# Splitting one weight transfer and the projection by queries/keys and values, and splitting GpSimd and thinning steps, in a two-layer kernel on eight cores

**Trace summary.** One profiled execution on the slowest core, in us unless ns is written; L12 is line 12 of the kernel. 1 busy time (PEld: TensorE's weight loads), 2 busy tenths in 40 slices (PEclk: granted clock), 3 DMA queues, 4 the chain that ended last, 5 costly groups with the idle time before them and its releaser, 6 DMA issues.

```text
span 197.3 us, 3449 instructions; the slowest of 8 cores (194.2 to 197.3 us)
## 1 busy us (share of the span) xinstructions
PE 165.9 (84%) x1206; PEld 128.7 (65%) x1206; DVE 129.9 (66%) x345; ACT 102.8 (52%) x204; POOL 77.5 (39%) x89
## 2 busy tenths in 40 slices
PE   1208999789988897899999889799999988878894
PEld 0106998758764454466876677699698777663793
DVE  1257597979654895683586497738990579996020
ACT  3130647863567731848498660533758579730520
POOL 5131451500798999349972701240049500001000
PEclk9999987999699999999999999999999999579999
DMA  6899970060000500000030830000000000000000
GB/s 174 220 365 313 347 242 5 0 213 2 5 1 14 203 2 2 3 2 3 1 107 3 292 133 3 0 0 0 2 3 0 2 3 0 0 0 0 3 0 27
DMA packets 3248, 13.29 MB, mean 67 GB/s; under 512 B 384, under 2 KB 672, under 8 KB 2848
## 3 DMA queue, kind: packets, MB, share of 16 engines
q1 hardware_dynamic: 3232, 13.08, 20.4%
HBM read 12.91 MB, written 0.13 MB: 66 GB/s over the span
## 4 chain that ended last, share of the span: by engine, by line
PE 46%; issue 21%; DVE 16%; DMA 5%; ACT 5%; POOL 4%; SPq 2%; POOLq 0%; DVEq 0%; ACTq 0%
PE pv_bank L1272 5%; PE pv_bank L1222 5%; PE bank L1103 5%; DMA cst<-in_consts 4%; PE bank L1205 4%; PE bank L1295 4%; PE bank L1163 4%; PE bank L1179 4%; PE bank L1104 3%; PE bank L1105 3%; ACT PT L708 2%; DVE mx L937 2%; PE bank L1183 2%; POOL att L500 2%; PE bank L1272 2%
## 5 line engine op out<-in xcount | busy, mean ns | idle before, releaser
L937 DVE TENSOR_REDUCE mx<-bank 128x1 f32<-128x384 f32 (+3 forms) x44 | 25.5, 634 | 12.5 <-PE bank L1183 12.4
L708 ACT ACTIVATE PT<-bank 128x512 f32<-128x512 f32 x40 | 20.9, 603 | 11.0 <-PE bank L1205 11.0
L507 POOL TENSOR_TENSOR ln_rs<-ln_ve,ln_half 128x2 f32<-128x2 f32 (+1 forms) x7 | 4.7, 676 | 47.6 <-DVE ln_ve L828 47.5
L1103 PE MATMUL bank<-h_hi,gua_hi 128*128 128x256 f32 x64 | 19.1, 299 | 1.4 <-DVE h_lo L848 1.4
L1104 PE MATMUL bank<-h_lo,gua_hi 128*128 128x256 f32 x64 | 18.1, 282 | 0.0
L1105 PE MATMUL bank<-h_hi,gua_lo 128*128 128x256 f32 x64 | 18.0, 282 | 0.0
L721 ACT ACTIVATE sg<-bank 128x256 f32<-128x256 f32 x20 | 7.5, 385 | 15.5 <-PE bank L1105 10.2
L602 ACT ACT_TABLE_LOAD x11 | 14.1, 1283 | 1.0 <-PEq L1450 0.8
L1103 PEld LDWEIGHTS bank<-h_hi,gua_hi 128*128 128x128 f32 x64 | 12.2, 190 | 3.2 <-issue 2.4
L651 ACT ACTIVATE hf<-bank,modT 128x256 f32<-128x256 f32 (+1 forms) x10 | 5.1, 545 | 17.2 <-PE bank L1129 14.8
L1103 PE MATMUL bank<-wq_hi,h_hi 128*128 128x512 f32 (+1 forms) x16 | 7.6, 473 | 7.6 <-DVE h_lo L848 7.6
(11 more groups left out here) (173 smaller groups left out, 438.5 us busy)
## 6 DMA issues: line engine op xcount, KB each, us to landing
wmod_s<-in_wmod SPq DMA_DIRECT2D x3, 768.0 KB, 12.4
raw<-in_wgu SPq DMA_DIRECT2D x4, 512.0 KB, 16.8
gub<-in_wgu SPq DMA_DIRECT2D x1, 2048.0 KB, 9.3
wdn_s<-in_wdn SPq DMA_DIRECT2D x1, 1024.0 KB, 20.4
w2a<-in_w2t SPq DMA_DIRECT2D x1, 1024.0 KB, 5.2
wq_raw<-in_wqkv SPq DMA_DIRECT2D x2, 384.0 KB, 7.3
wmodT_s<-in_wmodT SPq DMA_DIRECT2D x1, 512.0 KB, 5.1
woutp_s<-in_woutp SPq DMA_DIRECT2D x1, 512.0 KB, 3.5
```

The costliest lines, as they stand in the source:

```text
L708: last = a.activation(PT[:, slot, s], ps("st", b, g, u, s)[:], ACT.Exp)
L937: last = v.tensor_reduce(mx[:, group(b, g), t, 2 * i + s:2 * (i + n) - 1 + s:2], ps("mx", b, g, u, s)[:, 0:n * w].rearrange("p (j k) -> p ...
L1103: mm(dst, a_hi, b_hi, start=first, stop=False)
```

**Old kernel.**

| what | value |
|---|---|
| median of the timed runs | 199.58 us |
| the profiled execution: its time, span of the slowest core | 198.98 us, 197.3 us |
| spans of the eight cores | 194.2 to 197.3 us |
| busy PE, DVE, ACT, POOL | 165.9, 129.9, 102.8, 77.5 us |
| chain that ended last: PE, issue, DVE, DMA, ACT, POOL | 46%, 21%, 16%, 5%, 5%, 4% |
| stage 0 to 10 us: PE busy, DMA share | 1.80 us, 0.76 |
| stage 10 to 20 us: PE busy, DMA share | 4.35 us, 1.02 |
| stage 20 to 34 us: PE busy, granted clock | 13.98 us, 0.88 |
| stage 52 to 78 us: POOL busy, of 26 us | 24.54 us |
| load of the second half's input rows (256 KB) | issued at 3.11 us, landed 8.8 us later |

**Reference program.**

```python
h = _layernorm(x, axis=-1) * (1 + ca) + sa
# attention of layer 0: 512 rows, 256 wide, 16 heads of 16
qkv = jnp.einsum('bnh,hm->bnm', h, w_qkv)          # w_qkv: 256 x 768
q, k, v = jnp.split(qkv, 3, axis=-1)
q = rmsnorm(q, q_gamma); k = rmsnorm(k, k_gamma)
q = q * cos + rotate_half(q) * sin
k = k * cos + rotate_half(k) * sin
attn = softmax(mask(q @ k.T / np.sqrt(HD)))
x = x + ga * (attn @ v) @ w_out
# feed-forward of layer 0: 256 -> 1024 -> 256
h = _layernorm(x, axis=-1) * (1 + cb) + sb
h = jax.nn.silu(h @ w_gate) * (h @ w_up)
g = h.reshape(B, S, I // 4, 4)
_, idx = jax.lax.top_k(jnp.abs(g), 2)              # thinning: 2 of 4 are kept
x = x + gb * ((g * mask_of(idx)).reshape(B, S, I) @ w_down)
# layer 1: convolution, gates and a scan, then silu(h W1) * (h W3), Hadamard transform, W2
```

**Change tried.**

- The weights of queries, keys and values come in two transfers by columns (queries and keys 512 KB, then the second half's input rows, the constants, and the values' 256 KB) instead of two by rows of 384 KB each with constants and input rows behind them. The high part of the values' weights is one ScalarE step of its own, `wv_high`, placed behind `silu_row` and ahead of `ln_out`.
- `qkv_mm` becomes `qk_mm` and `v_mm`, `qkv_out` becomes `qk_out` and `v_out`, each with its own signal, next to each other in the list. GpSimd's `rotate` and VectorE's `rms_cos` wait for `qk_out` alone; `pv_mm` waits for `v_out`.
- Every GpSimd step of two or four operations (`split`, `w2_mix`, `scale_out`) becomes as many steps of one operation, in the same order, with waits and a signal each.
- `absolute` becomes two steps of two chunks; `sparsify` part 3 is cut into parts 3 and 4 (two multiplications each), and `down_mm` of the feed-forward block waits for them per pair of chunks, with the tiles as the inner loop.
- The order of steps on each engine stays otherwise the same.

```diff
-silu_c; ln_root 0 0; silu_T; ln_stats 0 0; tri; ln_norm 0 0; wq_high 0; mod_out 0 0 0; ln_T 0 0 0; ln_T 0 0 1; qkv_mm
-0; qkv_mm 1; wq_high 1; silu_row; wq_rest 0; wq_rest 1; wq_low 0; ln_lo 0 0 0; ln_lo 0 0 1; ln_T 0 1 0; ln_root 0 1;
...
+silu_c; ln_root 0 0; silu_T; ln_stats 0 0; tri; ln_norm 0 0; wq_high 0; mod_out 0 0 0; ln_T 0 0 0; ln_T 0 0 1; qk_mm
+0; v_mm 0; qk_mm 1; v_mm 1; wq_high 1; silu_row; wv_high; wq_rest 0; wq_rest 1; wq_low 0; ln_lo 0 0 0; ln_lo 0 0 1;
...
             load("wmodT", wmodT_s[:], wmodT)
-            for c in range(DC):
-                load(f"wqkv{c}", wq_raw[:, c], wqkv[:, c])
+            load("wqk", wq_raw[:, :, 0:2 * D], wqkv[:, :, 0:2 * D])
+            load("x1", first[:, H_END + TPH * D:], x1)
             load("consts", cst[:], consts)
-            load("x1", first[:, H_END + TPH * D:], x1)
+            load("wv", wq_raw[:, :, 2 * D:], wqkv[:, :, 2 * D:])
...
             def rotate(t):
 
-                pool.wait_ge(*done("qkv_out", t))
+                pool.wait_ge(*done("qk_out", t))
                 pool.wait_ge(*done("tables"))
...
-                for o in range(0, 4 * D, 2 * D):
-                    cols = slice(o, o + 2 * D)
-                    last = g.tensor_tensor(lo[:, cols], whole[:, cols], hi[:, cols].bitcast(F32), ALU.subtract)
-                last.then_inc(split_low, 1)
+                cols = slice(2 * D * part, 2 * D * part + 2 * D)
+                g.tensor_tensor(lo[:, cols], whole[:, cols], hi[:, cols].bitcast(F32), ALU.subtract).then_inc(sig["split_rest"], 1)
...
-            def scale_out(n):
+            def scale_out(n, j):
 
                 pool.wait_ge(*done("gates_out", n // 2))
                 pool.wait_ge(came[("wout", "wdn", "woutp", "w2")[n]], 16)
...
             def wq_high(c):
-                act.wait_ge(came[f"wqkv{c}"], 16)
-                a.copy(wq_hi[:, c], wq_raw[:, c]).then_inc(sig["wq_high"], 1)
+                act.wait_ge(came["wqk"], 16)
+                a.copy(wq_hi[:, c, 0:2 * D], wq_raw[:, c, 0:2 * D]).then_inc(sig["wq_high"], 1)
+
+            def wv_high():
+                act.wait_ge(came["wv"], 16)
+                a.copy(wq_hi[:, :, 2 * D:], wq_raw[:, :, 2 * D:]).then_inc(sig["wv_high"], 1)
...
-            def qkv_out(t):
-                act.wait_ge(*done("qkv_mm", t))
...
+            def qk_out(t):
+                act.wait_ge(*done("qk_mm", t))
+                qk = ps("qk_mm", t)[:]
                 a.activation(rr[:, t].rearrange("p a h d -> p (a h d)"), qk, ACT.Square)
-                a.copy(qn[:, t].rearrange("p a h d -> p (a h d)"), qk)
-                a.copy(vp[:, t, :, 0:HD], ps("v", t)[:, 0:D].rearrange("p (h d) -> p h d", d=HD)).then_inc(sig["qkv_out"], 1)
+                a.copy(qn[:, t].rearrange("p a h d -> p (a h d)"), qk).then_inc(sig["qk_out"], 1)
+
+            def v_out(t):
+                act.wait_ge(*done("v_mm", t))
+                act.wait_ge(pool_ready, POOL_READY)
+                a.copy(vp[:, t, :, 0:HD], ps("v_mm", t)[:, 0:D].rearrange("p (h d) -> p h d", d=HD)).then_inc(sig["v_out"], 1)
...
-            def absolute(b, q):
-                act.wait_ge(*done("hidden", 1, b, 4 * q + 3))
-                if nth[("absolute", b, q)] > 1:
-                    act.wait_ge(sig["sparsify"], 4 * (nth[("absolute", b, q)] - 1))
-                a.activation(ab[:], H[:, 4 * q:4 * q + 4], ACT.Abs).then_inc(sig["absolute"], 1)
+            def absolute(b, q, i):
+                act.wait_ge(*done("hidden", 1, b, 4 * q + 2 * i + 1))
+                if (b, q) != (0, 0):
+                    act.wait_ge(*done("sparsify", b if q else b - 1, 0 if q else 1, 1))
+                f = 4 * q + 2 * i
+                a.activation(ab[:, 2 * i:2 * i + 2], H[:, f:f + 2], ACT.Abs).then_inc(sig["absolute"], 1)
...
+            def qk_mm(t):
+                ts = slice(P * t, P * t + P)
+                claim(pe, "qk_mm", t)
...
+                last.then_inc(sig["qk_mm"], 1)
+
+            def v_mm(t):
+                ts = slice(P * t, P * t + P)
+                claim(pe, "v_mm", t)
...
+                last.then_inc(sig["v_mm"], 1)
...
                 pe.wait_ge(*done("causal" if c >= TPH * b else "exp", b, g, u))
+                pe.wait_ge(*done("v_out", c))
...
-                for t in tiles:
-                    for j in here:
-                        if n == 2:
-                            pe.wait_ge(*done(("skip", "gated")[part], j - half * part))
-                        if n == 3 and j % 2 == 0:
-                            pe.wait_ge(*done("hidden", 3, b, j // 2))
-                        act_t, w = srcs[j]
+                for j in here:
+                    if n == 1 and j % 2 == 0:
+                        pe.wait_ge(*done("sparsify", b, part, 3 + j % 4 // 2))
...
+                    act_t, w = srcs[j]
+                    for t in tiles:
                         last = mm(ps("y", n, b)[:, D * t:D * t + D], act_t[:, P * t:P * t + P], w,
```

More of the change, by code:

```diff
@@ L110 @@
[L110 to L119, removed]
@@ L125 @@
[L125 to L134, removed]
@@ L135 @@
[L135 to L154, removed]
@@ new lines @@
+v_out 1; pad_rows 2; ln_out 0 1 0; mod_mm 1 1 0; mod_mm 0 1 0; mod_mm 1 0 1; rms_mean 0; rms_exp 0; ln_out 0 1 1;
+qk_high 0; rope 1; rms_root 0; qk_high 1; ln_lo 0 1 0; ln_lo 0 1 1; mod_mm 0 0 1; qk_mm 2; v_mm 2; qk_out 2; v_out 2;
+rms_scale 0; qk_mm 3; v_mm 3; pad_rows 3; qk_out 3; v_out 3; rms_scale 1; qk_low 0; heads_out 0 0; heads_out 0 1;
+heads_out 0 2; heads_T 0 0; heads_out 0 4; heads_T 0 1; heads_T 0 2; heads_T 0 4; heads_T 0 5; heads_out 0 5; rms_exp
+1; mod_out 1 1 0; qk_low 1; mod_out 1 0 1; mod_out 0 0 1; mod_out 0 1 0; rms_cos 2; rms_cos 3; rms_mean 1; rope 2;
@@ new lines @@
+rope 3; scale_out 1 0; scale_out 1 1; scale_out 1 2; scale_out 1 3; rms_root 1; rms_scale 2; rms_scale 3; mod_mm 1 0
+0; heads_out 0 3; heads_out 0 6; split 0 0; split_rest 0 0 0; split_rest 0 0 1; heads_T 0 6; heads_T 0 3; warm 0;
+causal 0 0 0; rowmax 0 0 0; max_mm 0 0 0; causal 0 0 1; heads_T 0 7; max_mm 0 0 1; max_mm 0 0 2; causal 0 0 2; warm 1;
+mod_mm 0 1 1; mod_out 1 0 0; max_mm 0 1 0; qk_low 2; mod_mm 1 1 1; gates_T 0; max_T 0 0; max_mm 0 1 1; rowmax 0 0 1;
+rowmax 0 0 2; qk_high 2; heads_T 1 4; qk_high 3; heads_T 1 0; mod_out 0 1 1; qk_low 3; heads_T 1 5; heads_T 1 1;
@@ new lines @@
+pv_mm 0 0 0; exp 0 0 0; exp 0 0 1; pv_out 0 1; rowmax 1 0 6; max_mm 1 0 2; exp 0 0 2; rowmax 1 0 7; causal 0 1 1;
+causal 0 1 2; gates_out 1; exp 0 1 0; exp 0 1 1; heads_out 1 3; normalise 0 1; pv_mm 0 0 1; pv_mm 0 0 2; score_mm 0 1
+2; exp 0 1 2; max_mm 1 0 3; max_mm 1 0 4; max_mm 1 0 5; heads_out 1 6; heads_out 1 7; split 0 1; split_rest 0 1 0;
+split_rest 0 1 1; pv_mm 0 1 0; out_T 0 0; split 0 2; split_rest 0 2 0; split_rest 0 2 1; scale_out 0 0; split 0 3;
+split_rest 0 3 0; split_rest 0 3 1; pv_mm 0 1 1; pv_mm 0 1 2; max_mm 1 0 6; max_mm 1 0 7; out_T 0 1; normalise 0 0;
@@ new lines @@
+neg_out 1 0; warm 2; max_T 1 0; rowmax 1 1 1; att_out 0; max_mm 1 1 1; att_T 0; down_mm 0 0 0; exp 1 0 0; exp 1 0 1;
+exp 1 0 2; w2_mix 0 0 0; w2_mix 0 0 1; ln_root 1 0; causal 1 0 4; residual 0 0; score_mm 1 0 0; score_mm 1 0 1; w2_mix
+0 1 0; w2_mix 0 1 1; w2_mix 1 0 0; w2_mix 1 0 1; causal 1 0 5; ln_stats 1 0; causal 1 0 6; ln_norm 1 0; rowmax 1 1 2;
+rowmax 1 1 3; warm 3; ln_lo 1 0 0; ln_lo 1 0 1; score_mm 1 0 2; exp 1 0 3; rowmax 1 1 4; rowmax 1 1 5; ln_out 1 0 0;
+pv_mm 1 0 0; max_mm 1 1 2; score_mm 1 0 3; ln_T 1 0 0; ln_out 1 0 1; exp 1 0 4; exp 1 0 5; rowmax 1 1 6; max_mm 1 1 3;
@@ new lines @@
+ln_T 1 0 1; pv_mm 1 0 1; exp 1 0 6; score_mm 1 0 4; pv_mm 1 0 2; rowmax 1 1 7; max_mm 1 1 4; max_mm 1 1 5; gu_mm 1 0
+0; silu 1 0 0; split 1 0; split_rest 1 0 0; split_rest 1 0 1; silu 1 0 1; silu 1 0 2; score_mm 1 0 5; silu 1 0 3;
+score_mm 1 0 6; gu_mm 1 0 1; max_mm 1 1 6; max_mm 1 1 7; pv_mm 1 0 3; pv_mm 1 0 4; gu_mm 1 0 2; max_T 1 1; gu_mm 1 0
+3; absolute 0 0 0; absolute 0 0 1; exp 1 1 0; pv_mm 1 0 5; pv_mm 1 0 6; w2_mix 1 1 0; w2_mix 1 1 1; gu_mm 1 0 4;
+w2_mix 2 0 0; w2_mix 2 0 1; score_mm 1 1 0; score_mm 1 1 1; gu_mm 1 0 5; score_mm 1 1 2; hidden 1 0 0; hidden 1 0 1;
@@ new lines @@
+neg_out 1 1; causal 1 1 4; pv_mm 1 1 0; hidden 1 0 2; hidden 1 0 3; sparsify 0 0 0; pv_out 1 0; score_mm 1 1 3; pv_mm
+1 1 1; causal 1 1 5; causal 1 1 6; score_mm 1 1 4; gu_mm 1 0 6; sparsify 0 0 1; sparsify 0 0 2; w2_mix 2 1 0; w2_mix 2
+1 1; score_mm 1 1 5; score_mm 1 1 6; exp 1 1 1; sparsify 0 0 3; sparsify 0 0 4; pv_mm 1 1 2; pv_mm 1 1 3; pv_mm 1 1 4;
+gu_mm 1 0 7; pv_mm 1 1 5; out_T 1 0; exp 1 1 2; exp 1 1 3; pv_mm 1 1 6; exp 1 1 4; exp 1 1 5; exp 1 1 6; hidden 1 0 4;
+hidden 1 0 5; pv_out 1 1; hidden 1 0 6; silu 1 0 4; hidden 1 0 7; normalise 1 0; normalise 1 1; silu 1 0 5; silu 1 0
@@ new lines @@
+6; sparsify 0 1 0; sparsify 0 1 1; out_T 1 1; down_mm 1 0 0; silu 1 0 7; absolute 0 1 0; absolute 0 1 1; sparsify 0 1
+2; sparsify 0 1 3; sparsify 0 1 4; residual 0 1; att_T 1; down_mm 0 1 0; down_mm 1 0 1; ln_T 1 1 0; ln_stats 1 1; ln_T
```

(65 more changed lines are left out.)

71 lines of the change are left out of this document (32 added, 39 removed).

**Estimate beforehand.** The prediction took TensorE as bound by a serial front in the first 20 us and nearly full after; -1.1 - 0.6 - 0.5 + 0.3 = -1.9 us, from 199.58 to 197.7 us, range 195.2 to 199.8 us.

**Outcome.** Change in run time: -0.77%.

| | before | after |
|---|---|---|
| median of 9 timed runs | 198.83 us | 197.12 us |
| ratio after / before | | 0.9923, 95% interval 0.9896 to 0.9950 |
| profiled execution: time, span of its slowest core | 198.98, 197.3 us (core 3) | 197.29, 195.6 us (core 0) |
| first projection matmul, mean of 8 cores | 15.02 us | 14.30 us |
| third tile's projection, mean of 8 cores | 27.84 us | 27.96 us |

A forecast was written before the change was run, and what follows sets the result against it.

The forecast's parts named there:

- The front: First 20 us: queries' and keys' weights land near 8.8 us, reductions start near 10.6, 1.2 us earlier; counted as -1.1 us.
- The separate signals: Behind the front: queries and keys of a tile ready up to 1.9 us earlier; only 0.6 us reaches the end.
- The thinning: Split absolute value hides about half of 1.06 us once on the chain; down_mm's earlier start gives little; -0.5 us.
- The added waits: Extra waits and signals on GpSimd, full between 52 and 78 us, and on VectorE give back about 0.3 us.

**Why the prediction was right in sum, and where not.**

The forecast was 197.7 us, 1.9 us less than a median of 199.58 us; measured are 197.12 us, against 198.83 us for the kernel before in nine runs: 1.7 us less, 1.5 us by the ratio. The sum is right and its four terms are not: two gains were put too high, one too low, and one cost wasn't there. That the errors cancelled is luck.

**The main cause.** The gain comes from the separate signals for queries and keys and for values: alone they give a ratio of 0.9936 (0.9905 to 0.9968), 0.64 of the 0.77%. They bring VectorE's steps forward, so that TensorE no longer waits for the last modulation result ahead of the heads' transposes (1.2 us on the slowest core before). Moving only those VectorE steps forward in the old kernel, signals and transfers untouched, gave 0.9934 (0.9908 to 0.9960). The gain is made on some of the cores only. Every core has a stretch at 1.2 GHz that begins near 26 us. Where it lasted 6.8 us, TensorE had no wait at the transposes, and needed 12.7 us from the first product with the modulation weights to the first transpose in the old kernel and with the signals alone. Where it lasted 3.4 us, that interval fell from 12.6 to 11.2 us. Most such cores (five of seven in three kernels with the old transfers and signals) had also fallen to 1.2 GHz once more near 48 us and had needed 20.67 instead of 19.16 us from the heads' first transpose to the first `exp`; with the new signals or the new order none of seven did. Cores over 1.2 us behind the median core of their run numbered 1.6 per run, and one is enough to set the time; with the signals alone there were 0.3. The mean slowest core gains 1.4 us. The median core gains 0.4 us, most likely because cores that stood behind it now stand ahead; that is argued and not measured by itself.

**The front, forecast at -1.1 us.** The forecast had the weights of queries and keys land earlier, and with them everything up to the first projection matmul and behind it. The chain was read rightly: weights there at 8.9 us (forecast 8.8), reductions from 10.4 us (10.6), the first matmul 0.7 us earlier in the mean. The step that failed is that this would be carried to the end. The new transfers alone gave 0.9984 (0.9949 to 1.0019), 0.3 us. TensorE's next work is the products with the modulation weights, and it needs the last of the four transfers of these first. On the slowest core before, that transfer landed at 20.1 us, 3 us ahead of its use. In the kernel after it was issued 0.9 us later and landed at 22.2 us on the slowest core, where TensorE was ready at 21.3 us; three cores waited 0.3 to 1.0 us. The page before gives 12.4 us from issue to landing, but as the median of three of the four: the last one took 14.5 us then, and 15.7 us after. From the first projection matmul to the first `exp`, the five cores of the kernel after without such a wait need 38.2 to 39.3 us, nearly as with the old transfers and signals (38.0 to 39.1 us on the 17 cores with a first stretch of 6.8 us), so they keep the early start; those with the wait need 38.8, 40.1 and 40.7 us, the last with a first stretch at 1.2 GHz of 10.2 us. With 1.5 MB of these weights left out none waited, and the ratio to the kernel before was 0.9907 where the changed kernel has 0.9923, within overlapping intervals.

**The separate signals, forecast at -0.6 us.** The forecast was that squares and rotation of queries and keys begin up to 1.9 us earlier, but that TensorE, nearly full, passes on little of it. The first half is nearly right: with the signals alone the first squares are 1.3 us and the first rotation 1.55 us earlier in the mean. The term was mis-sized by half: measured -1.3 us. I cut it down because TensorE is "nearly full from 20 us on". Its busy share was an average: the same trace has one 1.2 us wait of TensorE for VectorE behind that stage, on just the core that set the time. And I took the clock as given, while in these kernels the wait and the second fall of the clock went away together.

**The thinning, forecast at -0.5 us.** The absolute values are made in two steps, and half of that time was to be hidden. Alone this gave 1.0006 (0.9974 to 1.0037), on the median core 0.2 us. The shorter wait for the absolute values is there (from 1.55 to 1.12 us), but VectorE then needs 7.86 instead of 7.60 us to the next group. The profile lists no idle time of VectorE in that stretch, and it has the same operations to do as before.

**The added waits, forecast at +0.3 us.** Not there: GpSimd's steps cut into single operations, alone, gave 1.0017 (0.9983 to 1.0051), with the median core the same to 0.01 us.

**What stays open.** The single parts' ratios add up to -0.6%, the whole is -0.8%; the intervals cover the difference. Whether the second low stretch came from TensorE's idle 1.2 us or from the transposes' place in time isn't told apart, as both kernels that removed it changed both; with the thinning alone two cores had the 1.2 us wait and no second stretch, so the wait is not enough by itself. The slowest core of the kernel after is still 1.6 us above its median core, where the signals alone have 0.9 us. The 10 us stretch is seen on such cores, and so is a lower clock in the last 6 us: in the eight runs of the kernel after, the four cores of one die have a mean granted clock of 0.961 or less in 28 of 32 cases, those of the other die in none, and their spans are 0.5 us longer in the mean (194.18 and 193.64 us). No run isolates either.

**What to carry to other kernels.**

Where the time is that of the slowest of several cores, list the spans and clocks of all of them first: here a fix worth 0.4 us on the median core was worth 1.4 us on the slowest, since it took away what made single cores late. When work starts earlier, look up when the data of the next step lands, transfer by transfer and not as a median, and what the clock does at that point. And split a signal where a consumer needs only the first part of what it covers, but follow that consumer to TensorE's next wait before sizing the gain; the busy share of a stage says nothing about a wait that stands in it.
